# Two row buffers for the remaining inverse counts at the start of layer 1

**Trace summary.** How to read it: one execution, slowest core, us unless ns; L and a number is a source line. 1 busy time by engine, 2 the same in 40 slices (tenths; PEclk the granted TensorE clock), 3 DMA queues, 4 the chain that set the end, 5 groups by cost and what they waited for, 6 DMA issues and landing times.

```text
span 5307.1 us, 73268 instructions
## 1 busy us (share of the span) xinstructions
PE 3849.6 (73%) x16470; PEld 3018.7 (57%) x16471; DVE 2446.7 (46%) x8664; ACT 1478.7 (28%) x3726; POOL 3165.5 (60%) x3309
## 2 busy tenths in 40 slices
PE   2655555556555555799999478898988988988886
PEld 1434444344343434566666357777777777777675
DVE  7455555455555555222222444454454454454421
ACT  1433343434333333222222012122122222122221
POOL 5777777777776774000000377777777777777344
PEclk9776677777676777899999789999999999999898
DMA  6344444444443432212211533344344343343222
GB/s 198 113 129 129 136 127 128 121 137 127 126 135 110 135 122 81 74 75 76 77 73 71 173 109 115 115 118 116 114 118 118 111 119 115 114 117 115 58 56 44
DMA packets 250556, 589.79 MB, mean 111 GB/s; under 512 B 60345, under 2 KB 113091, under 8 KB 243750
## 3 DMA queue, kind: packets, MB, share of 16 engines
q0 software_dynamic: 159744, 423.83, 28.3%
q1 hardware_dynamic: 70376, 139.85, 7.3%
q10 hardware_dynamic: 20000, 21.50, 1.2%
HBM read 499.61 MB, written 85.34 MB: 110 GB/s over the span
## 4 chain that ended last, share of the span: by engine, by line
PE 34%; issue 18%; POOL 17%; DVE 14%; DVEq 8%; DMA 6%; ACT 2%; POOLq 0%; ACTq 0%; SPq 0%
POOL G L294 17%; PE bank L460 9%; PE bank L1118 6%; PE bank L1161 4%; PE bank L1102 3%; DMA out_dram<-G,S 3%; PE bank L1091 3%; PE bank L1150 3%; DVE S L331 3%; DVE acc L363 2%; DMA G<-table,idx_slot 2%; DVEq L470 1%; DVE dst_hot L543 1%; PE bank L1041 1%; ACT G L314 1%
## 5 line engine op out<-in xcount | busy, mean ns | idle before, releaser
L294 POOL DMA_INDIRECT G<-table,idx_slot x3136 | 2991.7, 954 | 1067.6 <-issue 947.5
L460 PE MATMUL bank<-G,S 128*128 128x264 f32 (+1 forms) x6272 | 1737.6, 434 | 491.1 <-ACT G L314 191.6
L460 PEld LDWEIGHTS bank<-G,S 128*128 128x128 f32 x6272 | 1336.4, 217 | 802.0 <-issue 280.5
L314 ACT ACTIVATE G<-G,edge_val 128x256 f32<-128x256 f32 x1568 | 665.5, 496 | 0.0
L363 DVE SCALAR_TENSOR_TENSOR acc<-bank,marks_t,acc 128x264 f32 (+1 forms) x784 | 382.1, 487 | 567.1 <-PE bank L460 301.1
L709 POOL TENSOR_TENSOR ln_rs<-ln_ve,minus_half 128x2 f32<-128x2 f32 x50 | 34.8, 697 | 826.1 <-DVE ln_ve L1606 826.1
L1161 PE MATMUL bank<-wx,qh 128*128 128x256 f32 x2048 | 480.6, 389 | 5.9 <-DVE acc L1741 4.4
L559 PE MATMUL bank<-inv_win,dst_hot 128*128 128x24 bf16 x1568 | 110.7, 186 | 514.5 <-DVE dst_hot L543 507.2
L1150 PE MATMUL bank<-qT,wx 128*128 128x256 f32 x2048 | 470.8, 383 | 0.0
L334 DVE TENSOR_SCALAR S<-iota,lane_t,val_t 128x128 f32<-128x128 f32 x1568 | 441.6, 358 | 10.8 <-issue 3.2
L1161 PEld LDWEIGHTS bank<-wx,qh 128*128 128x128 f32 x2048 | 397.7, 196 | 65.4 <-issue 9.0
(11 more groups left out here) (285 smaller groups left out, 3382.4 us busy)
## 6 DMA issues: line engine op xcount, KB each, us to landing
table<-Y SPq DMA_DIRECT2D x200, 256.0 KB, 2.0
G<-table,idx_slot POOLq DMA_INDIRECT x3136, 2.8
wx<-dst_dram SPq DMA_DIRECT2D x45, 1024.0 KB, 5.6
wx<-in_W ACTq DMA_DIRECT2D x16, 512.0 KB, 13.7
wx<-in_x SPq DMA_DIRECT2D x5, 1280.0 KB, 13.3
table<-acc SPq DMA_DIRECT2D x5, 1280.0 KB, 6.2
x_dram<-wx SPq DMA_DIRECT2D x25, 256.0 KB, 2.2
dst_hot<-x_dram SPq DMA_DIRECT2D x25, 256.0 KB, 2.8
```

The lines of the kernel that those rows point to most:

```text
L294: pool.indirect_dma_start(G[:, k, j, 0:D], None, table[:, :], bass.IndirectOffsetOnAxis(ap=idx_slot[:, k, j:j + 1], axis=0),).then_inc(gat ...
L314: last = nc.scalar.activation(G0[:, k, j, 0:D], G0[:, k, j, 0:D], ACT.Copy, scale=edge_val[:, bass.ds(g * 4 + j, 1)])
L460: mm = pe.matmul(bank[k % BANKS][:, 0:width], S[:, k % HOTS, j, :], G[:, k, j, 0:width], start=(j == 0), stop=(j == 3))
```

**Starting point.**

- median of three runs: 5312.96 us
- the profiled execution, its span: 5308.9 us, 5307.1 us
- busy share of the span: PE 73%, DVE 46%, ACT 28%, POOL 60%
- chain that ended last, by engine: PE 34%, issue 18%, POOL 17%, DVE 14%, DMA 6%
- 2850 to 2958 us (end of the table): PE busy 102.20 of 108 us, POOL 4.17, granted clock 1.00
- 2958 to 2998 us: PE busy 3.11 of 40 us, POOL 29.74, DMA 356 GB/s
- 2998 to 3033 us: PE busy 5.94 of 35 us, POOL 0.73, DMA 73 GB/s
- 4000 to 4500 us (layer 1): PE busy 445.31 of 500 us, POOL 379.05, granted clock 0.96

**Computes.**

```python
# layer 1, r = 8 edge types
seg = dst * r + edge_type
sums = segment_sum(x[src], seg, n * r)
cnt = segment_sum(ones_like(src), seg, n * r)
mean = (sums / maximum(cnt, 1.0)[:, None]).reshape(n, r, fin)
out = relu(einsum('nri,rio->no', mean, W) + x @ W_root + bias)
```

**Modification.** The one tensor `rest_at` now holds two row buffers: the first is the place of `S1`, the second that of `qh` (the experts' hidden rows in layer 1). The first of the remaining row loads is issued once the last batch's expert products are done (`f2_ps`), ahead of the last eight table stores. The other three follow the table stores and the last root product; each waits for the load before it and for the turn before the last one. The small loads (`gw`, `gbb`, `b1e`, `b2e`) are issued behind them. DVE begins its inverse turns without waiting for the table stores, and waits for these afterwards. The half of the buffer is worked out in a register each time rows are read.

```diff
-            S1 = sb("S1", [P, HOTS, 4, P], F32, last)
-            dst_rest = S1[:, :, :, :].rearrange("p k j d -> p (k j d)").bitcast(I16)
+            rest_at = sb("rest_at", [P, 2 * TE // 2], F32, last)
+            S1 = rest_at[:, 0:TE // 2].rearrange("p (k j d) -> p k j d", k=HOTS, j=4)
+            qh = rest_at[:, TE // 2:].rearrange("p (s f t) -> p s f t", s=2, f=KF)
+            dst_rest = rest_at[:, :].bitcast(I16)
...
+        def rest_rows(eng, j, at=0, size=TE):
+            half = rest_half[eng.engine]
+            eng.reg_sub(half, j, inverse_reg[eng.engine])
+            eng.reg_mod(half, half, 2)
+            return dst_rest[:, bass.ds(eng.snap(half, min_val=0, max_val=1) * TE + at, size)]
...
-                v.tensor_scalar(dst_hot[:, k % 2, :], rows[:, k * GE:(k + 1) * GE], marks_t[:, k, 2:3], None,
+                v.tensor_scalar(dst_hot[:, k % 2, :], rows(k * GE, GE), marks_t[:, k, 2:3], None,
                                 ALU.is_equal).then_inc(s["inv_hot"], 1)
...
+            first = sp.snap(inverse_reg[sp.engine], min_val=0, max_val=TURNS)
+            with sp.If(first < TURNS):
+                sp.wait_ge(s["f2_ps"], NB)
+                load_rows(sp, sp.snap(inverse_reg[sp.engine], min_val=0, max_val=TURNS - 1), dst_rest[:, 0:TE])
             store_table(NB - 1)
             for r in range(4):
                 sp.wait_ge(y_out[r], 16 * (NT + 1))
+            sp.wait_ge(s["root_ps"], NT)
+            with sp.If(first + 1 < TURNS):
+                with sp.Fori(first + 1, TURNS) as j:
+                    rows = rest_rows(sp, j)
+                    sp.wait_ge(s["rows_in"], j * 16).then_inc(s["sp_passed"], 1)
+                    sp.wait_ge(s["rows_free"], j)
+                    load_rows(sp, j, rows)
             sp.dma_start(gw[:, :, :], gate_w.rearrange("(k p) n -> p k n", p=P)).then_inc(s["last_in"], 16)
...
-            sp.wait_ge(s["root_sb"], NT + 2)
-            inverse_rest(sp, lambda j: inverse_turn_sp(sp, j, dst_rest))
...
-            for r in range(4):
-                dve.wait_ge(y_out[r], 16 * (NT + 1))
-
             dve.drain().then_inc(seg[1]["mm"], RINGS[1])
             dve.drain().then_inc(seg[1]["added"], BANKS)
-            inverse_rest(dve, lambda j: inverse_turn_dve(dve, j, dst_rest, True))
+            inverse_rest(dve, lambda j: inverse_turn_dve(dve, j, lambda at, size: rest_rows(dve, j, at, size), True))
             dve.drain()
             dve.reg_mov(extra_dve, 0)
+            for r in range(4):
+                dve.wait_ge(y_out[r], 16 * (NT + 1))
             dve_first_hots(1)
```

More of the change, by code:

```diff
@@ L211, in gnn_ffn_two_layers @@
             qT = sb("qT", [P, 2, KD, TOK], F32, last)
-            qh = sb("qh", [P, 2, KF, TOK], F32, last)
             gw = sb("gw", [P, KD, NE], F32, last)
@@ L273, in gnn_ffn_two_layers @@
             "cw_ready cwT_ps cwT_sb bias_ps u1_ps u1_sb u2_ps u2_sb o_ready o_out "
-            "pool_passed "
+            "pool_passed sp_passed "
             "q_out picks_ready rank_ps hot_ready lists_ps sums_out plan_ready total_ps "
@@ L476, in some_wide, with load_rows @@
             return eng.snap(wide_reg[eng.engine], min_val=0, max_val=SPAN + NT)
+        def load_rows(sp, j, rows):
+            sp.dma_start(rows, dst_dram.rearrange("(a g) -> a g", a=1)[:, bass.ds(j * TE, TE)].to_broadcast([P, TE])
+                         ).then_inc(s["rows_in"], 16)
         def inverse_turn_sp(sp, j, rows):
             sp.wait_ge(s["rows_free"], j + 1)
-            sp.dma_start(rows, dst_dram.rearrange("(a g) -> a g", a=1)[:, bass.ds(j * TE, TE)].to_broadcast([P, TE])
-                         ).then_inc(s["rows_in"], 16)
+            load_rows(sp, j, rows)
[4 more added lines that the diff above has]
+            return dst_rest[:, bass.ds(eng.snap(half, min_val=0, max_val=1) * TE + at, size)]
         def inverse_turn_dve(dve, j, rows, wide=False):
@@ L513, in wide_group @@
                         dve.drain()
-                        v.tensor_scalar(dst_hot[:, 0, :], rows[:, bass.ds(k * GE, GE)], tile_base[:, bass.ds(t, 1)],
+                        v.tensor_scalar(dst_hot[:, 0, :], rows(k * GE, GE), tile_base[:, bass.ds(t, 1)],
                                         lane_f[:, :], ALU.subtract, ALU.is_equal).then_inc(s["wide_hot"], 1)
@@ L669, in gnn_ffn_two_layers @@
                        (("pe", nc.tensor), ("dve", nc.vector), ("sp", nc.sync))}
+        rest_half = {e.engine: e.alloc_register(f"rest_half_{n}") for n, e in (("dve", nc.vector), ("sp", nc.sync))}
         range_regs = [nc.vector.alloc_register(f"range_dve{n}") for n in range(2 * RINGS[1])]
@@ L1497, in _ @@
                                    4: [lambda: inverse_counts(b)]},
-                        lambda j: inverse_turn_dve(dve, j, dst_turn))
+                        lambda j: inverse_turn_dve(dve, j, lambda at, size: dst_turn[:, at:at + size]))
             dve.drain()
@@ L1637, in _ @@
             start_sums(NB - 1)
+            dve.drain().then_inc(seg[1]["mm"], RINGS[1])
+            dve.drain().then_inc(seg[1]["added"], BANKS)
+            inverse_rest(dve, lambda j: inverse_turn_dve(dve, j, lambda at, size: rest_rows(dve, j, at, size), True))
+            dve.drain()
+            dve.reg_mov(extra_dve, 0)
             for r in range(4):
                 dve.wait_ge(y_out[r], 16 * (NT + 1))
-            dve.drain().then_inc(seg[1]["mm"], RINGS[1])
-            dve.drain().then_inc(seg[1]["added"], BANKS)
-            inverse_rest(dve, lambda j: inverse_turn_dve(dve, j, dst_rest, True))
-            dve.drain()
-            dve.reg_mov(extra_dve, 0)
             dve_first_hots(1)
```

**Outcome.** Run time stayed within half a per cent, down by 0.39%.

The changed kernel takes 5291.56 us, the median of 7 runs (5285.14 to 5299.02), against 5312.96 us before. The ratio is 0.9961, with a 95% interval of 0.995 to 0.9972: 21.4 us or 0.4% faster. The profiled execution is the fastest of the seven, 5285.14 us with a span of 5283.4, and so shows 23.7 us less span than the profile before.

What follows compares the result with a forecast made beforehand. The prediction took POOL's stop, waiting for PE behind four inverse turns and their row loads, to bound the gain; last landing 2992 plus 12.4 starts PE near 3005, 28 us earlier: 5313 minus 28 is 5285 us, range 5275 to 5299.

Steps and rivals of the forecast that it cites:

- the stop is what is paid: POOL in layer 1: its 39.35 us stop shrinks by 28 us, cap 39, and the earlier restart carries to the end.
- The feared limit on the other side: PE, busy most of layer 1, cannot use an earlier start; part of the slower case, 5318 us, slower given 0.02.
- the first load lands unseen and turn one starts at about 2957: Layer seam: first row load issued near 2940 lands well before 2957; turn one starts about 2957 instead of 2977.
- The feared loss: Table-store queue: first load delays last stores by about 4.7 us, POOL starts that much later; 5318 us, slower given 0.02.
- the later loads set the pace: Inverse turns: three loads of 13, 12, 8 us land near 2971, 2984, 2992; PE starts near 3005, 28 us earlier.
- the turn: DVE inverse turn: 9.5 us from load landing to next issue, plus perhaps 2 us of new register arithmetic.
- the register arithmetic costs 2 us a turn: DVE inverse turns: new register arithmetic for each of a turn's eight groups adds perhaps 2 us to a turn.

**Why the prediction was right, and where its sum was off.**

The main cause of the measured outcome: POOL's gathers pace layer 1, and POOL stood still, its ring full, until PE could use the first one-hot matrix, which waits for four inverse turns on DVE. The change brings that moment forward by taking 34.6 us of waiting for row loads out of DVE's path, and puts 15.0 us back: 7.1 us of range reading that the loads used to cover and 7.9 us of new register arithmetic (7.0 us of it as idle time ahead of the comparisons). POOL's stop falls from 39.35 to 18.22 us, and the time falls by 21.4 us, from 5312.96 to 5291.56.

**That the stop is what is paid: right, and shown.** The prediction said that an earlier restart of POOL carries to the end one for one, up to its cap of 39 us. With three of the four turns left out the stop was 0.30 us and the kernel 37.8 us faster than before. In six traces the stop and the span from the first gather moved together within 1 us. The feared limit on the other side, that PE is too busy to use an earlier start, didn't show: with three turns left out PE was busy 895.01 of the 1000 us from 3500 to 4500 us, and the span from the first gather was still 38.9 us shorter, for 39.05 us less of stop.

**That the first load lands unseen and turn one starts at about 2957: right.** The first load, issued at 2938.91, had landed by 2944.53, and turn one's first operation behind the wait for its rows starts at 2957.47, with no wait for a DMA. The feared loss, table stores held up by the load in their queue, didn't come: POOL's first gather starts 2.99 us after the last store's issue ends (2940.93 plus 13.21 to 2957.13), against 2.94 before (2942.66 plus 13.21 to 2958.81), and the issue of these stores begins 3.33 us after the copy of the last batch's transposed rows (2937.60), against 3.32 before (2939.34).

**That the later loads set the pace: wrong.** The prediction let three loads of 13, 12 and 8 us follow one another, landing near 2971, 2984 and 2992, and put PE's start 12.4 us behind the last landing, at 3005, a gain of 28 us. In the trace of the changed kernel these loads took about 9 us each and landed near 2966, 2978 and 2991, and no turn waited for one. The third and the fourth load waited for DVE instead: each goes into a half that is free only when a turn has ended. The waits of SyncE's queue, 2935 to 3010 us, show it (line 480 issues the row loads; total us, times, longest):

```profile
SPq L480 <- DVEq L563: 6.7, 2, 4.4
```

With two buffers and the first load put back behind the table stores, only that first load was waited for (10.8 us), the other three never. What sets the pace is DVE: four turns one after another, from 2955.49, where DVE opens turn one by copying its `marks`, to 3009.57, the first one-hot matrix, 54.1 us or 13.5 us a turn. PE started at 3010.74, not 3005.

So the term of the sum that was mis-sized is the turn. The prediction put it at 9.5 us plus 2 us of arithmetic, 11.5 us; it measured 13.5 us. The 9.5 us was counted from a load's landing and leaves out the range reading, which takes 1.8 us ahead of a turn's first operation and hid behind the load before. Four turns of the prediction's length from 2957 would have put PE near 3004, almost where its chain of loads put it: that its two paces came out alike is chance, and adding up the turns alone would not have mended the sum.

The balance, from rows of DVE: before, its stage lasts from 2958.90 to 3032.23, 73.3 us. Minus 34.6 us of load waits, plus 7.1 us of range reading (four reads of 1.12 us with what surrounds them), plus 7.9 us of arithmetic ahead of the comparisons (32 times three register instructions of 53, 51 and 85 ns, by medians), gives 53.7; the trace has 54.1, the rest being small differences. The stage also begins 1.7 us earlier against POOL's first gather, since DVE no longer waits for the table stores. So 73.3 - 54.1 + 1.7 = 20.9 of the stop's 21.1 us.

**That the register arithmetic costs 2 us a turn: right.** From a turn's first operation to the start of its last comparison DVE took 6.0 us before and 8.0 us after. With the half of the buffer worked out once a turn instead of once a group this was 6.7 us, and 1.1 us more stood at the starts of the four turns together; the stop falls by another 4.0 us, and the kernel took 25.3 us less than before (ratio 0.9951, 0.9937 to 0.9965), an interval that overlaps that of the change itself.

**The two parts apart.** With the first load ahead and one buffer the kernel gained 5.2 us, with two buffers and no load ahead 12.9 us, together 21.4 (on another chip, against its own runs of before). Each part alone also pays the arithmetic, about 8 us; together it is paid once, while range reading comes out for each turn whose load no longer covers it. Neither run is one part by itself: both keep the change's new order, with the four small loads (`gw`, `gbb`, `b1e`, `b2e`) behind the row loads. With two buffers and no load ahead, the first load was issued 0.77 us ahead of POOL's first gather instead of 2.65 us behind it and took 9.98 instead of 15.62 us (why it was shorter is not shown), and the wait for it fell by 7.3 us without any help of the second buffer. Seen from the whole change, taking away the second buffer lengthens POOL's stop by 14.9 us, and taking away the early first load by 8.8 us. What the order of the small loads is worth alone stays open.

For the loads, the Trainium skill's page "DMA: Bandwidth & Descriptors", section "Anatomy of one DMA — SWDGE (gpsimd) path", gives a time of about 2.0 us plus the bytes at 436 GB/s, from transfers issued by GpSimd; for 1,024 KB an estimate by it is 4.4 us. The last two loads of the kernel before, issued by SyncE when the DMA engines moved 73 GB/s (2998 to 3033 us), took 4.68 and 4.75 us, 0.3 us over the estimate; in the stretch from 2958 to 2998 us, beside the experts' weights (356 GB/s in all), the same load took 9.05 and 15.62 us. After the change no turn waited for a load, whatever its length.

**What to carry to other kernels.**

When loads are to be hidden, add up what is left with all of them gone: the engine's own turns, with the small work that it did while it waited, and compare that sum with the loads' own chain; the longer one is the new pace. Count a turn from its first instruction and not from the landing of its load. An address worked out in registers inside a loop was paid on the path here once no load was waited for, about 2 us a turn; worked out once a turn, it gave 4.0 us of POOL's stop back. And where a producer with a full ring stands still, its stop is the price and the cap of the gain: here 39 us, of which 18 are left.

**What the runs showed of the hardware.**

Three register instructions of DVE's queue ahead of each of 32 comparisons took 53, 51 and 85 ns (medians), and 24 of the comparisons started about 0.3 us late: these 0.19 us of register work weren't hidden behind the operations around them, of 0.25 and 0.37 us. In the kernel before, without the three instructions, all idle time ahead of the 32 comparisons was 0.7 us. Reading a turn's 16 range values into registers took 1.11 to 1.13 us each time, and in the changed kernel stood in about 1.8 us of idle time ahead of the turn's first operation. A broadcast load of 1,024 KB took 4.7 us with little else moving (73 GB/s) and 9.05 to 15.62 us while 356 GB/s were moved.
